# Sixteen row scatters of a token group: in one run, or in four batches of four with waits between them

**Trace summary.** How to read it: one execution, slowest core, us unless ns; L and a number is a source line. 1 busy time by engine, 2 the same in 40 slices (tenths; PEclk the granted TensorE clock), 3 DMA queues, 4 the chain that set the end, 5 groups by cost and what they waited for, 6 DMA issues and landing times.

```text
span 1139.8 us, 30446 instructions
## 1 busy us (share of the span) xinstructions
PE 975.5 (86%) x7933; PEld 952.9 (84%) x7933; DVE 813.6 (71%) x2696; ACT 589.0 (52%) x1314; POOL 743.3 (65%) x600
## 2 busy tenths in 40 slices
PE   6898888789884079999999999999999999999900
PEld 4788788788784069999999999999999999999800
DVE  5778778787767047777777777777777777777658
ACT  4867777777773034444444444444444444444333
POOL 1067767777777726757766675765657667676785
PEclk9989899899998579999999999999999999999955
DMA  9134333433434358878877788778887888887579
GB/s 317 40 113 143 138 133 135 143 137 133 143 142 163 131 161 177 158 152 185 156 145 167 145 164 185 153 152 174 157 187 149 158 187 160 181 160 155 73 232 374
DMA packets 157605, 183.96 MB, mean 161 GB/s; under 512 B 19273, under 2 KB 147314, under 8 KB 157554
## 3 DMA queue, kind: packets, MB, share of 16 engines
q0 software_dynamic: 55936, 79.89, 36.0%
q1 hardware_dynamic: 100992, 103.50, 30.3%
q10 hardware_dynamic: 626, 0.01, 0.0%
HBM read 85.63 MB, written 101.35 MB: 164 GB/s over the span
## 4 chain that ended last, share of the span: by engine, by line
PE 69%; DVE 14%; issue 7%; ACT 6%; POOL 2%; DMA 1%; DVEq 0%; ACTq 0%; SPq 0%; POOLq 0%
PE h L647 13%; PE h L649 13%; PE h L648 13%; PE yb L667 7%; PE yb L665 7%; PE yb L666 7%; PE xt L631 6%; POOL slot_rows L541 2%; DVE s_all L1384 2%; DVE s_all L1381 2%; DVE raw L1128 1%; ACT L857 1%; DVE act L1115 1%; DVE e_marked L1187 1%; DVE raw L1137 1%
## 5 line engine op out<-in xcount | busy, mean ns | idle before, releaser
L647 PE MATMUL h<-xh,w_hl 128*128 (+1 forms) x1392 | 411.8, 296 | 2.6 <-DVE xl L1109 2.6
L649 PE MATMUL h<-xl,w_hl 128*128 (+1 forms) x1392 | 399.7, 287 | 0.0
L648 PE MATMUL h<-xh,w_hl 128*128 (+1 forms) x1392 | 397.7, 286 | 0.0
L541 POOL DMA_INDIRECT slot_rows<-rows,dest_idx x256 | 255.0, 996 | 125.5 <-issue 74.3
L559 POOL DMA_INDIRECT y_sum<-rows,y_idx x128 | 202.5, 1582 | 181.3 <-DMA y_sum<-yw,y_idx 119.1
L886 ACT ACTIVATE acth<-act 128x256 fp32r<-128x256 f32 x348 | 126.1, 409 | 309.6 <-PE yb L667 305.7
L647 PEld LDWEIGHTS h<-xh,w_hl 128*128 128x128 f32 x1392 | 268.4, 193 | 3.8 <-issue 3.2
L649 PEld LDWEIGHTS h<-xl,w_hl 128*128 128x128 f32 x1392 | 269.6, 194 | 0.0
L648 PEld LDWEIGHTS h<-xh,w_hl 128*128 128x128 f32 x1392 | 269.1, 193 | 0.0
L1122 DVE TENSOR_TENSOR actl<-act,acth 128x256 fp32r<-128x256 f32 x348 | 132.7, 423 | 148.6 <-ACT acth L886 148.5
L665 PE MATMUL yb<-w_hl,acth 128*128 128x256 f32 x696 | 200.2, 288 | 8.3 <-DVE actl L1122 5.8
(11 more groups left out here) (214 smaller groups left out, 1456.9 us busy)
## 6 DMA issues: line engine op xcount, KB each, us to landing
rows<-slot_rows SPq DMA_DIRECT2D x143, 289.0 KB, 3.7
raw<-L_ffn_w SPq DMA_DIRECT2D x96, 256.0 KB, 3.9
slot_rows<-rows SPq DMA_DIRECT2D x32, 289.0 KB, 3.3
x_all<-L_attn_x SPq DMA_DIRECT2D x16, 512.0 KB, 6.1
y_sum<-yw SPq DMA_DIRECT2D x32, 256.0 KB
out<-s_all SPq DMA_DIRECT2D x32, 256.0 KB, 6.3
slot_rows<-rows,dest_idx POOLq DMA_INDIRECT x256
w_hl<-y_sum POOLq DMA_DIRECT2D x12, 256.0 KB, 6.7
```

Of the source, the lines that this page charges most:

```text
L541: ins = pool.indirect_dma_start(slot_rows, bass.IndirectOffsetOnAxis(dest_idx[slot][:, t, k:k + 1], 0), rows[slot][:, t, :], None, bounds_ ...
L647: mm(out, high, xh[:, k, cols], start=(k == 0), stop=False)
L648: mm(out, low, xh[:, k, cols], start=False, stop=False)
L649: ins = mm(out, high, xl[:, k, cols], start=False, stop=(k == KD - 1))
```

**Timings so far.**

| | before |
|---|---|
| median of the timed runs | 1142.24 us |
| the profiled execution's own time | 1141.73 us |
| its span in the trace | 1139.8 us |
| PE (TensorE matmul) busy | 975.5 us, 86% |
| DVE (VectorE) busy | 813.6 us, 71% |
| POOL (GpSimd) busy | 743.3 us, 65% |
| ACT (ScalarE) busy | 589.0 us, 52% |

**Computes.**

```python
x = L0_attn_x                                  # (4, 2048, 256) float32
xn = _layernorm(x)
s = recurrent(xn)                              # gated linear recurrence along the sequence, then a projection
g = _silu(ffn(xn))
return x + s * g

def _forward(x, wg, w1, w2, w3, sw1, sw2, sw3):   # ffn: N = 8192 tokens, E = 32 experts, K = 4
    cap = max(1, int(CAP_FACTOR * N * K / E))      # 1280 rows for one expert
    w, idx = _gate(xf, wg)
    fe = idx.reshape(-1)
    oh = jax.nn.one_hot(fe, E, dtype=jnp.int32)
    pos = (jnp.cumsum(oh, axis=0) * oh).sum(-1) - 1
    dest = jnp.where(pos < cap, fe * cap + pos, E * cap)
    ...
    xe = xp[buf_tok].reshape(E, cap, DIM)
    h = silu(einsum('ecd,edh->ech', xe, w1)) * einsum('ecd,edh->ech', xe, w3)
    out = einsum('ech,ehd->ecd', h, w2) * buf_w.reshape(E, cap, 1)
    y = zeros.at[buf_tok].add(out)
    z = silu(xf @ sw1) * (xf @ sw3) @ sw2          # the shared expert
    return y + z
```

**Modification.** Between the four tiles of a group's scatters GpSimd now waits. Before the second tile's four scatters of group g it waits until pair 2g + 3 has its activations split; before the third tile's, until the upward matmuls of pair 2g + 4 are done; before the fourth tile's, until pair 2g + 4 has its activations split. The last group has none of these waits and the one before it only the first. Numbers of scatters, their addresses, data and order stay as they were.

```diff
+        def is_near_end(g):
+            return isinstance(g, int) and g >= GROUPS - 2
+
...
+            def pace(g, t):
+                if t == 1:
+                    hold(actl_ready, 2 * (2 * g + 4))
+                elif t == 2 and not is_near_end(g):
+                    hold(h3_ready, 2 * g + 5)
+                elif t == 3 and not is_near_end(g):
+                    hold(actl_ready, 2 * (2 * g + 5))
+
             def scatter(g, turn, slot):
                 hold(dispatch_ready, g + 1)
                 for t in range(GT):
+                    if not is_last(g):
+                        pace(g, t)
                     for k in range(K):
                         ins = pool.indirect_dma_start(
                             slot_rows, bass.IndirectOffsetOnAxis(dest_idx[slot][:, t, k:k + 1], 0),
```

**Forecast.** GpSimd's scatters were taken to bound the first phase, TensorE the expert phase, which starts on the last scatter. Group 8's 3.6 us delay passes to the end: 1142.2 + 3.6 = 1145.8 us, 8 in 10 between 1143.4 and 1149.5 us.

**Effect.** About level: a run takes 0.32% more time than it did.

| | before | after |
|---|---|---|
| median of the timed runs (13 each) | 1141.81 us | 1144.96 us |
| ratio, 95% interval | | 1.0032 (1.0024 to 1.0041), that is 3.7 us more (2.7 to 4.7) |
| span of the profiled execution | 1139.8 us | 1142.3 us |
| start of the first scatter | 62.66 us | 61.78 us |
| first scatter to last scatter, by their starts | 335.85 us | 338.84 us |

The kernel became slower by about what was forecast. The lower rows are starts, and differences of starts, in the two traces: the stream of scatters grew by 3.0 us, and what comes behind it hardly changed. The stream also began 0.9 us earlier in the trace after, so the two spans differ by 2.5 us only. That start is not steady: in the eight traces of this case (before, after and six experiments) it lies between 61.67 and 64.44 us, so traces are compared from the first scatter or from an address on.

The account below looks back on a forecast made before the run.

Parts of the forecast that it names:

- GpSimd bounds the first phase: First phase, 62.7 to 399.5 us: 256 scatters of about 0.98 us plus 0.30 us issue set its length; TensorE idles 38.3 us.
- the waits themselves are free: Added waits between scatter tiles: one already met costs nothing visible, since the 0.30 us gap is there anyway.
- a delay early on is partly given back: First phase: GpSimd waits for addresses about 4 us in all, last at group 8; after that no delay is won back.
- The step that was off: Group 7's third tile waits for pair 18's h3 until about 226.3 us; group 8 starts 3.6 us late, at 236.6 us.
- The strongest case against: First phase: spread scatters speed other engines, group 8's addresses come over 6 us earlier, about 1139.5 us; chance of faster 0.06.
- the row buffers would still be free in time: First phase: the later end of the row buffers' scatters still lies some us ahead of their reuse.

**Why the prediction was right, and where its sum was off.**

**The main cause.** The first phase ends when GpSimd has issued its last scatter. Before the change GpSimd had 4.1 us of slack in which it waited for addresses, at groups 4 and 8. The added waits hold it for longer than that (5.5 us, at the second tile of group 0 and the third of group 3) and leave it behind its input from then on: group 8 started 4.9 us behind its addresses instead of 1.0 us, and no later wait gives anything back. From the first to the last scatter it took 338.84 us against 335.85 us, 3.0 us more. Of these, 1.4 us are idle time and 1.6 us are scatters that took longer than usual, and no slack was left to take them up. Timed, the kernel took 3.7 us more (2.7 to 4.7).

**That GpSimd bounds the first phase: shown.** The prediction said that GpSimd sends its 256 scatters at a fixed pace and TensorE waits at the end for the last of them. Four more scatters behind the last group, 5.1 us of GpSimd's work, made the kernel 4.7 us slower (2.7 to 6.6) and lengthened TensorE's idle time from 38.3 us to 44.3 us. The Trainium skill, Perfetto Trace Analysis, section Identifying the Most-Contended Engine, advises to read the bottleneck engine from its share of busy time. Over the whole span that would be VectorE with 71% before GpSimd with 65% (for TensorE, 86% busy with matmuls, the page wants other measures instead). That is not the engine that ends the first phase: from 380 to 400 us TensorE, ScalarE and VectorE are not busy at all before the change, and GpSimd is, at 0.98 us of every 1.285 us. The page's next section, Optimization Strategy, allows for stretches with different busiest engines, and this case agrees: from the first scatter to the end of the last GpSimd is busy for 255.0 of 336.8 us (76%), VectorE for 69% and ScalarE for 66%. TensorE's matmuls make 76% as well, so busy time alone does not decide; the four scatters at the end do.

**That the waits themselves are free, and cost only where GpSimd idles for them: shown.** With as many waits (43) at the same places, all met already, the kernel took as long as before (-1.4 to 1.5 us), and the gaps stayed at 0.30 us.

**That a delay early on is partly given back: shown in direction, and more was left than expected.** GpSimd waits for the addresses of groups 4 and 8 for 4.1 us in all before the change. Four more scatters in the first group cost 2.6 us (1.3 to 4.0), not 5.1 us, and those two waits were gone; but the slack alone would have left 1.0 us. With the upward-matmul wait in groups 1, 5, 9 and 13 alone, 1.0 us of idle time in group 1 and 0.2 us in group 5 were put in, group 4's wait was 1.3 us shorter, and nothing was lost at the end (-1.9 to 0.8 us).

**The step that was off: which wait decides, and its size.** The prediction had group 7's third tile wait for pair 18's upward matmuls until 226.3 us and start group 8 at 236.6 us, 3.6 us late, and with it the end. That time was read from the wrong line: 226.43 us is when VectorE read the result. The matmul that raises the count is an earlier line, in the timeline of PE of the kernel before:

```profile
224.15 0.41 PE L649 MATMUL h<-xl,w_hl 128*128 128x256 f32 x1
```

It ends at 224.56 us, 1.9 us before VectorE reads. The kernel after gives the time from such an end to the scatter that it releases. The next two lines are the last upward matmuls of pairs 10 and 18, from its timeline of PE:

```profile
139.09 0.41 PE L662 MATMUL h<-xl,w_hl 128*128 128x256 f32 x1
...
222.50 0.28 PE L662 MATMUL h<-xl,w_hl 128*128 128x256 f32 x1
```

The first ends at 139.5 us, and group 3's third tile, which waits for it, starts at 140.32 us, 0.8 us later (0.82 or 0.83 us in all five waits of this kind that bound, in three traces). With 224.6 + 0.8 us and eight scatters (10.3 us) group 8 would have been put at 235.7 us, 2.7 us late instead of 3.6 us. In the kernel after, the wait in group 7 did not bind: pair 18's matmuls ended at 222.8 us, and the tile would have started at 224.31 us anyway. The last wait that bound was that of group 3's third tile, 2.42 us; the prediction had not worked out this one. With the upward-matmul wait in groups 3, 7 and 11 alone, group 3's took 6.08 us, group 7's a gap of 0.58 us, and the kernel was 2.3 us slower (0.9 to 3.8).

**What made up for it.** That 3.6 us was forecast and 3.7 us was measured is partly luck: the wait named did not bind, its time was read too late by 0.9 us, and a term that was left out made up the difference. That term is the scatters that take longer than 0.98 us. Before the change, those ahead of group 8 (1.7 us) fell into time in which GpSimd would have waited for addresses; after it GpSimd never idles behind 140.32 us, and every one is paid (1.8 us from there to group 8). Ahead of group 8 idle time grew by 1.4 us and long scatters by 1.1 us, which is group 8's delay of 2.5 us counted from the addresses of group 0. The two terms are not independent. Without long scatters group 7's third tile would have come at 222.6 us (140.32 us and 64 steps) and would have waited until 223.6 us (222.8 + 0.8 us), which puts group 8 at 233.9 us; by this estimate the waits alone make 1.7 of the 2.5 us, and the long scatters the other 0.8 us. Group 8's addresses came 1.35 us earlier behind those of group 0 (169.13 us against 170.48 us). That lengthened the distance from them to the last scatter (170.82 us against 166.48 us) but did not help, since GpSimd was behind.

**What makes a scatter long: seen in the traces, tested by no run.** All 117 scatters over 1.10 us in the eight traces overlap a scan of VectorE or one of its elementwise instructions on two tensors in SBUF. These two lines of the kernel before show its second longest scatter:

```profile
127.52 0.74 DVE L1137 TENSOR_TENSOR_SCAN raw<-raw 8x256 f32<-8x256 f32 x1
127.63 1.43 POOL L541 DMA_INDIRECT slot_rows<-rows,dest_idx  x1 [0.30 <-issue]
```

In the eight traces (before, after and six experiments) 77 scatters start 0.10 to 0.51 us into such a scan of 0.68 or 0.74 us, and all 77 are long (1.03 to 1.43 us), the longer the earlier in the scan they start. Of the 164 scatters behind 375 us, when VectorE has finished, none is longer than 1.00 us. So how many are long depends on where the scatters fall beside VectorE's instructions, and a change that shifts them can change the number.

**What stays open.** Long scatters make 3.6 to 5.5 us in the eight traces, and 5.1 us also where all the added waits were met already and the time did not move, so it isn't shown that this change lengthens them in most executions. Nor is it shown whether group 8's addresses came earlier through the change: TensorE's granted clock was 0.92 against 0.90 in the stretch from pair 12 to pair 18, and in the other six traces the distance was 170.1 to 170.9 us. How the 3.7 us divide between idle time and long scatters is thus known only for one trace each.

**The strongest case against** was that spread scatters would let the other engines run faster and bring 1139.5 us. The addresses of group 15 came 306.4 us behind those of group 0, against 303.9 us before, so the other engines did not finish the groups sooner. In that trace the granted clock of TensorE was 0.50, its lower level (1.2 GHz), from 309 to 312 us, where it was 1.00 (2.4 GHz) before the change; in the 3 us ahead of it TensorE had been busy for 1.4 us, and for 1.5 us before the change. And an earlier address would not have helped a GpSimd that is behind. The prediction also held that the row buffers would still be free in time: in the lists of waits of both kernels ScalarE, which writes them, waits for no scatter.

**What to carry to other kernels.**

A stream of work at fixed pace that ends a phase is worth as much as the moment at which it last waited for its input: count from there, and ask of every added wait whether a later wait gives it back. An engine can set the end of a phase at three quarters busy when the rest is its own issue gap. Read the time at which a semaphore rises from the instruction that raises it, not from the one that reads the result; and before adding waits to a chain, remember that its idle time also absorbs instructions that another engine makes long.

**What the runs showed of the hardware.**

- An indirect scatter of 128 rows of 1156 bytes held GpSimd for 0.98 us and was followed by a gap of 0.30 us, whether a wait that was already met stood between two of them or not.
- Some scatters took longer than 1.0 us, 19 of 256 before and 27 after, up to 1.51 us; what they took beyond 0.98 us makes 3.6 to 5.5 us in the eight traces. All 77 that started 0.10 to 0.51 us into a scan of VectorE were among them.
- From the end of the last upward matmul to the start of the waiting scatter it was 0.82 or 0.83 us, in five waits.
- GpSimd's busy time is not the time of the transfer. The last scatter's slice ended at 401.60 us, and the first expert load, which waits until all have landed, went out at 403.46 us, 1.9 us later, as this line of the DMA queue of the kernel after shows. The Trainium skill, Perfetto Trace Analysis, section Per-instruction lifecycle: what the profiler-reported window actually captures, says that such a slice ends when the descriptors are written, not when the data has moved. The trace agrees that the landing comes behind the slice; what its end marks no run here shows.

```profile
403.46 1.91 SPq L458 DMA_DIRECT2D rows<-slot_rows  x4
```
